# A layer of attention and quantised feed-forward: two-part fp16 projections, maxima of head 0 among the projections, resident values, an earlier shift

## The chip, the cores and the metric

One core of one Trainium2 chip. The metric is the device time of one execution in microseconds (us), the median of three runs. The engines are PE (TensorE), DVE (VectorE), ACT (ScalarE), POOL (GpSimd) and SP (SyncE, which issues all the DMAs here).

## The reference

```python
xn = layernorm(x)                              # x: [4, 2048, 256]
q, k, v = xn @ w_q.T, xn @ w_k.T, xn @ w_v.T   # 16 heads of 16
attn = (softmax(q @ k.T / 4) @ v) @ w_o.T      # per batch and head
x_q = mxfp4(xn, delta_act)                     # blocks of 32, scale a power of two times a factor
w_q4 = mxfp4(weight, delta_w)
out = x + attn + (x_q @ w_q4.T + bias)
```

All of it in float32.

## The kernel before, in words

The work is 64 pairs of batch and head, g = 0 to 63, and 16 chunks n of 512 tokens, four to a batch. It runs in stages.

**Projections** (16 chunks; the four of batches 1 and 2 in a hardware loop). For each chunk DVE takes statistics (`stats_of`, L937), ACT the deviation (L582), DVE normalises (L949), PE transposes x by an fp32 identity (L688) into PSUM, and ACT (L616) and DVE copy the turned x back. For each of four blocks j (two of q, two of k) PE multiplies in fp32 (L715) into one of two banks, ACT takes the high fp16 part with a scale (L609), and DVE the low fp16 part from the same bank (L1000); SP stores both. PE then makes the values (L723), ACT copies them into `vbuf` with columns of ones beside them (32 columns a head, 16 of them values), and SP stores them to DRAM. SP loads chunk n+2 at the top of chunk n (L323), behind the last store of chunk n-1; DVE takes the statistics of chunk n+1 at the top of chunk n. In the first chunks DVE and ACT also quantise the weight of the linear part.

**Prologue of maxima.** Exact maxima of each row of scores are needed before the exponentials. A unit is a pair (tile of 128 queries, half p of the keys): two matmuls of 512 columns (`row_scores`, L741) into a bank pair of `ps_m`, and one reduction on DVE (L1037). Head g's maxima are taken LEAD = 7 tiles ahead, so before head 0 there are 23 tiles, 46 units. Between them DVE computes the parameters of all the tiles of the quantised product (`tile_params`, L1024 to L1032). POOL splits the maxima into two fp16 parts (`split_shift`), PE transposes them (L749), ACT copies them (L640) and SP writes them as two rows beside head 0's q (L385): the shift.

**Main loop**, 64 heads of 16 steps t. The order on PE is written out in `head`: four score matmuls (L804) on rows 0 to 49, each followed by a maxima matmul for a later head (L741) on rows 64 to 111, which run side by side in the array; and two half steps of values (`values`, L769), each four column tiles of 32 columns in fp32 (`vop`, loaded for each head, L346) over 256 columns of the exponentials (ACT, L650). Inside it stand the tile of the quantised product (L779, L787), the shift of head g+1 (after step 11), and for heads from 16 on two half products of the output (L794). PE waits at the top of a head for its loads and for its shift.

SP's order in `head`: f_x (L416), the attention rows and sums of head g-1 (L392, L395), its sums reloaded for a reciprocal on DVE at step 4 (L1062), the loads of head g+3 (L343, L346), the inverses, one tile of normalised output (L432, L435), in heads 60 and 63 the loads for the tail (L443 the rows, L446 the inverses broadcast), then the shift of head g+1 (L385), then the store of an output tile (L453).

**Tail.** The last batch's output is made at the end: POOL normalises the rows that were loaded, the last head's quotient is turned by DVE, PE multiplies by wo, DVE adds, SP stores.

POOL clears buffers at the start (`vbuf` to ones, the 32 rows of ones of `kop`, `o_quot`), and in the main loop quantises the tiles (L494).

Of the kernel before, what the change touches and what calls it, by code (L numbers as in the profile page):

```python
# [7 lines left out]
F32 = mybir.dt.float32  # L27
BF16 = mybir.dt.bfloat16
F16 = mybir.dt.float16
# [5 lines left out]
P = 128  # L35
# [26 lines left out]
SHIFT_UNIT = 2.0 ** 15  # L62
SLOTS = 4
LEAD = 7
LOAD = 16 * (4 * NPR + 1)
VE = 2 * HD
# [30 lines left out]
def build(nc, x, wqkT, wqk_rows, wvT, woT, weight, bias, delta_w, delta_act, out):  # L97
# [4 lines left out]
    values_dram = nc.dram_tensor("values", [B * H, P, KB * VE], F32).ap()  # L102
# [4 lines left out]
    with ExitStack() as ctx:  # L107
# [13 lines left out]
        wqk = sb("wqk", [P, KK, 2 * D])  # L121
        wv = sb("wv", [P, KK, D])
        w_row = sb("w_row", [P, 4, D])
        r_amax = sb("r_amax", [P, 4])
        r_exp = sb("r_exp", [P, 4], I32)
        r_half = sb("r_half", [P, 2], I32)
        r_bits = sb("r_bits", [P, 4], I32)
        qk_scale = sb("qk_scale", [P, 4])
# [6 lines left out]
        w_raw = sb("w_raw", [P, 2, D])  # L135
# [6 lines left out]
        w_xs = sb("w_xs", [P, 2, D])  # L142
        w_mag = sb("w_mag", [P, 2, D])
        w_rest = sb("w_rest", [P, KK, D])
        w_parts = sb("w_parts", [P, 3, KK, D], BF16)

        x_in = sb("x_in", [P, 2, TC, D])
# [3 lines left out]
        rstd4 = sb("rstd4", [P, TC])  # L151
        tile_amax = sb("tile_amax", [P, NG, NBLK])
        tile_pow = sb("tile_pow", [P, NG, NBLK])
        params = sb("params", [P, NG, NPAR])
        xn = sb("xn", [P, 2, TC, D])
        xT = sb("xT", [P, 2, KK, QC])
        split = sb("split", [P, 4, 2, QC], F16)
        vbuf = sb("vbuf", [P, 2, H, TC, VE])

        qop = sb("qop", [P, SLOTS, S], F16)  # L160
        kop = sb("kop", [P, SLOTS, S], F16)
        vop = sb("vop", [P, SLOTS, KB, VE])
        probs = sb("probs", [P, PROBS, NJ, QC])
        maxes = sb("maxes", [P, 2, KB, 2])
# [9 lines left out]
        o_quot = sb("o_quot", [P, QC // 32, 32])  # L174
        o_norm = sb("o_norm", [P, QC])
# [17 lines left out]
        a_tail = sb("a_tail", [P, KK, S])  # L193
        y_tail = sb("y_tail", [P, KB, D])
        inv_tail = vbuf[:].rearrange("p a h t e -> p (a h t e)").rearrange("p (k s) -> p k s", k=KK)
# [11 lines left out]
        def shift_bank(g):  # L207
            return ps_s[0:2 * KB, RING[g, "shift", 0, 0][0] if g >= 0 else 0, 0:P // 2].bitcast(F16)
# [5 lines left out]
        s_wl = sem("projection_weights_loaded")  # L214
        s_w = sem("linear_weights_loaded")
        s_wn = sem("weight_rows_loaded")
        s_qs = sem("qk_scale_step")
        s_ones = sem("key_ones_ready")
        s_wd = sem("w_dve_step")
# [10 lines left out]
        s_xT0 = sem("xT_first_half_ready")  # L230
        s_xT1 = sem("xT_second_half_ready")
        s_pj = sem("projection_ready")
        s_c1 = sem("high_part_ready")
        s_c2 = sem("low_part_ready")
# [3 lines left out]
        s_vst = [sem(f"values_stored{p}") for p in range(2)]  # L238
# [20 lines left out]
        s_rst = sem("inverses_stored")  # L259
        s_fx = [sem(f"f_x_loaded{p}") for p in range(2)]  # L260
# [60 lines left out]
        def _(sp):  # L321
# [5 lines left out]
            sp.dma_start(wqk[:], wqkT.rearrange("(k p) n -> p k n", p=P)).then_inc(s_wl, 16)  # L327
            sp.dma_start(w_row[:], wqk_rows.rearrange("(j p) i -> p j i", p=P)).then_inc(s_wn, 16)
            load_chunk(1, 1)
            sp.dma_start(wv[:], wvT.rearrange("(k p) n -> p k n", p=P)).then_inc(s_wl, 16)  # L330
            for dst, src in ((w_raw[:], weight.rearrange("(o p) i -> p o i", p=P)),
                             (w_delta[:], delta_w.rearrange("(o p) b -> p o b", p=P)),
                             (act_scale[:, 0:1], delta_act.rearrange("(a n) -> a n", a=1).to_broadcast([P, 1])),
                             (wo[:], woT.rearrange("(k p) n -> p k n", p=P)),
                             (bias_b[:], bias.rearrange("(a n) -> a n", a=1).to_broadcast([P, D]))):
                sp.dma_start(dst, src).then_inc(s_w, 16)

            def load_head(b, h, s):

                for op, which, parts in ((qop, 0, Q_PARTS), (kop, 1, K_PARTS)):  # L340
                    for top in (0, MAX_ROW):
                        for r, part in enumerate(parts):
                            sp.dma_start(op[top + r * HD:top + (r + 1) * HD, s, :],  # L343
                                         parts_dram[bass.ds(b, 1), which, part, bass.ds(h * HD, HD), :]
                                         .rearrange("b p t -> (b p) t")).then_inc(s_ld[s], 16)
                sp.dma_start(vop[:, s].rearrange("p k e -> p (k e)"),  # L346
                             values_dram[bass.ds(b * H + h, 1)].rearrange("g p e -> (g p) e")
                             ).then_inc(s_ld[s], 16)

            def batch(b, last):  # L350
                for c in range(CPB):
                    n = b * CPB + c
                    if not (last and c >= CPB - 2):
                        sp.wait_ge(s_xn, TC * (n + 1))
                        load_chunk(n + 2, c % 2)
                    for j in range(4):
                        sp.wait_ge(s_c2, 4 * n + j + 1)
                        half = (j % 2) * P
                        sp.dma_start(parts_dram[bass.ds(b, 1), j // 2, :, half:half + P, c * QC:(c + 1) * QC]
                                     .rearrange("b c p t -> p (b c) t"), split[:, j]).then_inc(s_pst[j], 16)  # L360
                    sp.wait_ge(s_ve, 2 * (n + 1))
                    sp.dma_start(values_dram[bass.ds(b * H, H), :, c * TC * VE:(c + 1) * TC * VE]
                                 .rearrange("h p e -> p h e"),
                                 vbuf[:, c % 2].rearrange("p h t e -> p h (t e)")).then_inc(s_vst[c % 2], 16)
                    if last:
                        load_head(0, c, c)

            batch(0, False)
            with sp.Fori(1, B - 1) as b:
                batch(b, False)  # L370
            for j in range(4):
                sp.wait_ge(s_pst[j], 16 * CPB)
            for p in range(2):
                sp.wait_ge(s_vst[p], 16 * CPB // 2)
            sp.wait_ge(s_ones, 1)
            batch(B - 1, True)
            for j in range(4):
                sp.wait_ge(s_pst[j], 16 * NCH)
            for p in range(2):
                sp.wait_ge(s_vst[p], 16 * NCH // 2)  # L380
# [6 lines left out]
            sp.dma_start(f_x[:, 0], xf_dram[FIRST_TILE * P:(FIRST_TILE + 1) * P, :]).then_inc(s_fx[0], 16)  # L387
            load_shift(0, 0)
# [22 lines left out]
            def head(g):  # L411
# [9 lines left out]
                if g and g + SLOTS - 1 < NG:  # L421
                    sp.wait_ge(s_pv, g)
                    load_head((g + SLOTS - 1) // H, (g + SLOTS - 1) % H, (g - 1) % SLOTS)
                if g:
                    store_inverses(g - 1)
                if g >= H:
# [22 lines left out]
                if g < NG - 1:  # L449
                    load_shift(g + 1, (g + 1) % SLOTS)  # L450
# [21 lines left out]
        def _(pool):  # L472
            for k, m in enumerate((identf, identb, identh)):
                pool.memset(m[:], 0.0).then_inc(s_const, 1)
                pool.wait_ge(s_const, 2 * k + 1)
                pool.affine_select(out=m[:], in_=m[:], compare_op=ALU.not_equal, fill=1.0, base=0,
                                   pattern=[[-1, P]], channel_multiplier=1).then_inc(s_const, 1)
            pool.memset(eps_col[:], EPS).then_inc(s_const, 1)
            pool.memset(o_quot[:], 0.0).then_inc(s_const, 1)
            pool.memset(vbuf[:], 1.0).then_inc(s_const, 1)  # L480
            pool.wait_ge(s_const, 9)
            pool.memset(kop[32:MAX_ROW, :, :], SHIFT_UNIT).then_inc(s_ones, 1)

# [86 lines left out]
            pool.wait_ge(s_ta, 3)  # L570
            pool.wait_ge(s_oi, 1)
# [5 lines left out]
        def _(act):  # L577
            act.wait_ge(s_const, 9)

# [15 lines left out]
            def copy_xT(n, par):  # L595
                act.wait_ge(s_tp, 2 * n + 1)
                act.activation(xT[:, par, 0], ps_m[:, 0, 0], ACT.Copy).then_inc(s_xT0, 1)

            deviation(0)
            copy_xT(0, 0)  # L600
            act.wait_ge(s_qs, 8)

            def batch(b, last):
                for c in range(CPB):
                    n = b * CPB + c
                    for j in range(4):
                        act.wait_ge(s_pj, 4 * n + j + 1)
                        act.wait_ge(s_pst[j], 16 * n)
                        act.activation(split[:, j, 0], ps_s[:, j % 2], ACT.Copy,  # L609
                                       scale=qk_scale[:, j:j + 1]).then_inc(s_c1, 1)  # L610
# [499 lines left out]
```

## Time and profile before

| | |
|---|---|
| runs | 2771.73, 2770.47, 2766.03 us; median 2770.47 |
| profiled execution | 2769.16 us, span 2767.4 us |
| PE busy | 2684.7 us, 97% |
| DVE busy | 2519.8 us, 91% |
| ACT busy | 2394.1 us, 87% |
| POOL busy | 834.4 us, 30% |
| maxima on DVE, L1037 | 2048 of 1214 ns |
| exponentials on ACT, L650 | 4096 of 595 ns |
| values on PE, L769 | 16384 of 391 ns (four run side by side) |
| DMA | 158.93 MB, mean 57 GB/s |

Matmul durations overlap, as matmuls are pipelined; a busy share of PE is no share of its peak. The granted clock (PEclk) is 1.00 at 2.4 GHz and 0.50 at 1.2 GHz. An idle time is named after what ended it. An engine that is busy all through a stage bounds it, if what it does can't move; a stage without such an engine is bound by waits.

### The profile page before, as it was taken

What the parts mean: (1) busy time and instruction counts of PE and PEld (TensorE: products, weight loads), DVE (VectorE), ACT (ScalarE), POOL (GpSimd) and SP (SyncE); (2) the same over time, 40 slices, a digit from 0 to 9 for tenths busy, and PEclk for the clock granted to TensorE, in tenths of its full rate; (3) what the DMA queues carried; (4) which work ended last, traced back from release to release, by engine and by line L of the source; (5) the groups of instructions that cost most, each with busy time, mean ns of one, the idle gap of its engine ahead of it and who ended that gap; (6) DMA issues with size and microseconds to landing.
All of it is one profiled execution on the core that took longest, in us unless ns stands there. A gap on an engine that the chain in (4) does not pass through costs nothing.

```text
span 2767.4 us, 64186 instructions
## 1 busy us (share of the span) xinstructions
PE 2684.7 (97%) x26052; PEld 796.6 (29%) x26052; DVE 2519.8 (91%) x2570; ACT 2394.1 (87%) x4584; POOL 834.4 (30%) x1314
## 2 busy tenths in 40 slices
PE   7998999999999999999999999999999999999898
PEld 4551222222222222222222222222222222222223
DVE  7769999999999999999999999999999999999871
ACT  3331999999999999999999999999999999999895
POOL 1001322233332333323333233323333233332341
PEclk9995999999999999999999999999999999999999
DMA  5782011111111111111111111111111111111201
GB/s 181 223 237 61 23 41 38 41 32 32 39 40 42 50 39 44 50 52 48 36 46 52 52 42 40 48 52 49 39 46 48 52 45 40 46 52 51 76 18 54
DMA packets 169050, 158.93 MB, mean 57 GB/s; under 512 B 43483, under 2 KB 143195, under 8 KB 168279
## 3 DMA queue, kind: packets, MB, share of 16 engines
q1 hardware_dynamic: 168759, 154.88, 19.6%
q8 instruction: 204, 3.34, 0.5%
q14 instruction: 87, 0.71, 0.1%
HBM read 102.89 MB, written 51.23 MB: 56 GB/s over the span
## 4 chain that ended last, share of the span: by engine, by line
PE 90%; ACT 5%; DVE 3%; SPq 1%; issue 1%; DMA 0%; POOL 0%; POOLq 0%; DVEq 0%; ACTq 0%
PE ps_o L769 41%; PE ps_s L804 36%; PE ps_s L715 3%; ACT probs L650 3%; PE ps_s L794 2%; PE ps_m L741 2%; DVE maxes L1037 2%; PE ps_s L787 2%; PE ps_m L723 1%; ACT o_raw L635 1%; PE ps_s L779 1%; SPq L343 1%; PE ps_m L860 0%; PE ps_s L749 0%; PE ps_m L688 0%
## 5 line engine op out<-in xcount | busy, mean ns | idle before, releaser
L1037 DVE TENSOR_REDUCE maxes<-ps_m 128x1 f32<-128x1024 f32 x2048 | 2351.7, 1214 | 107.8 <-PE ps_m L741 107.8
L650 ACT ACTIVATE probs<-ps_s 128x512 f32<-128x512 f32 x4096 | 2215.8, 595 | 159.3 <-PE ps_s L804 118.8
L769 PE MATMUL ps_o<-probs,vop 128*32 128x256 f32 x16384 | 1297.3, 391 | 0.0
L741 PE MATMUL ps_m<-kop,qop 48*128 48x512 f16 x4096 | 1270.0, 387 | 13.5 <-DVE maxes L1037 10.4
L804 PE MATMUL ps_s<-qop,kop 50*128 50x512 f16 x4096 | 1247.6, 382 | 29.5 <-ACT probs L650 21.4
L769 PEld LDWEIGHTS ps_o<-probs,vop 128*32 128x32 f32 x16384 | 330.0, 108 | 760.0 <-issue 386.2
L804 PEld LDWEIGHTS ps_s<-qop,kop 50*128 50x128 f16 x4096 | 251.6, 93 | 897.5 <-ACT probs L650 751.2
L488 POOL TENSOR_SCALAR shift_unit<-negmax 128x16 f32<-128x16 f32 x64 | 13.0, 203 | 904.2 <-DVE negmax L1042 904.2
L741 PEld LDWEIGHTS ps_m<-kop,qop 48*128 48x128 f16 x4096 | 241.7, 94 | 76.7 <-DVE maxes L1037 67.8
L538 POOL TENSOR_TENSOR f_sum<-f_sum,f_quant 128x256 f32<-128x256 f32 x48 | 34.8, 724 | 530.8 <-ACT f_quant L661 530.8
L715 PE MATMUL ps_s<-xT,wqk 128*128 128x512 f32 x256 | 117.9, 608 | 8.2 <-DVE split L1000 5.5
L609 ACT ACTIVATE split<-ps_s,qk_scale 128x512 f16<-128x512 f32 x64 | 43.9, 686 | 74.8 <-PE ps_s L715 70.0
L1000 DVE SCALAR_TENSOR_TENSOR split<-ps_s,qk_scale,split 128x512 f16<-128x512 f32 x64 | 48.0, 751 | 50.4 <-ACT split L609 48.5
L538 POOL TENSOR_TENSOR y_tail<-f_sum,f_quant 128x256 f32<-128x256 f32 x16 | 11.6, 724 | 241.2 <-ACT f_quant L661 241.2
L560 POOL TENSOR_TENSOR o_tile<-f_sum,f_second 128x256 f32<-128x256 f32 x48 | 34.9, 728 | 151.7 <-ACT f_second L671 151.5
L513 POOL TENSOR_SCALAR f_c<-f_c 128x256 f32<-128x256 f32 x64 | 69.4, 1084 | 0.0
L516 POOL TENSOR_SCALAR f_c<-f_c 128x256 f32<-128x256 f32 x64 | 68.5, 1071 | 0.0
L515 POOL TENSOR_SCALAR f_c<-f_c 128x256 f32<-128x256 f32 x64 | 68.5, 1070 | 0.0
L715 PEld LDWEIGHTS ps_s<-xT,wqk 128*128 128x128 f32 x256 | 47.5, 193 | 69.2 <-issue 43.9
L794 PE MATMUL ps_s<-wo,a_tile 128*128 128x256 f32 x192 | 67.1, 431 | 0.0
L723 PE MATMUL ps_m<-wv,xT 128*128 128x256 f32 x256 | 57.9, 379 | 0.0
L640 ACT ACTIVATE shift_rows<-ps_s 32x128 f16<-32x128 f16 x64 | 16.2, 253 | 44.4 <-PE ps_s L749 44.4
(112 smaller groups left out, 1140.8 us busy)
## 6 DMA issues: line engine op xcount, KB each, us to landing
qop<-parts SPq DMA_DIRECT2D x384, 64.0 KB, 2.2
kop<-parts SPq DMA_DIRECT2D x384, 64.0 KB, 2.2
parts<-split SPq DMA_DIRECT2D x64, 256.0 KB, 3.6
values<-vbuf SPq DMA_DIRECT2D x16, 1024.0 KB, 5.9
vop<-values SPq DMA_DIRECT2D x64, 256.0 KB, 2.8
x_in<-x SPq DMA_DIRECT2D x16, 512.0 KB, 6.6
f_x<-x SPq DMA_DIRECT2D x64, 128.0 KB, 2.1
attn<-o_raw SPq DMA_DIRECT2D x252, 32.0 KB, 1.7
```

Source lines behind the costliest of these rows:

```text
L513: pool.tensor_scalar(f_c2[:], f_c2[:], HALF_STEP, -HALF_STEP, ALU.add, ALU.add).then_inc(s_fp, 1)
L515: pool.tensor_scalar(f_c4[:], f_c4[:], ONE_STEP, -ONE_STEP, ALU.add, ALU.add).then_inc(s_fp, 1)
L516: pool.tensor_scalar(f_c6[:], f_c6[:], TWO_STEP, -TWO_STEP, ALU.add, ALU.add).then_inc(s_fp, 1)
L650: act.activation(probs[:, (KB * g + t) % PROBS, j], score_bank(g, t, j), ACT.Exp, scale=SCALE).then_inc(s_pr, 1)
L715: mm = pe.matmul(ps_s[:, j % 2], wqk[:, k, j * P:(j + 1) * P], xT[:, c % 2, k], start=(k == 0), stop=(k == KK - 1))
L723: mm = pe.matmul(ps_m[:, 1, t // 2, (t % 2) * D:(t % 2 + 1) * D], xT[:, c % 2, k, t * P:(t + 1) * P], wv[:, k], start=(k == 0), stop=(k == ...
L741: mm = pe.matmul(ps_m[:, p, c], qop[MAX_ROW:MAX_ROW + KR, s, tile * P:(tile + 1) * P], kop[MAX_ROW:MAX_ROW + KR, s, (2 * p + c) * QC:(2 * ...
L769: mm = pe.matmul(ps_o[32 * j:32 * j + VE, cols], vop[:, g % SLOTS, t], probs[:, (KB * g + t) % PROBS, j, cols], start=(t == 0 and half == ...
L787: mm = pe.matmul(sum_bank(g, "quant"), f_qT[:, k], w_parts[:, w, k], start=(k == 0 and w == 0), stop=(k == KK - 1 and w == 2))
L794: pe.matmul(sum_bank(g, what), a_tile[:, k], wo[:, k], start=True, stop=True).then_inc(done, 1)
L804: pe.matmul(score_bank(g, t, j), kop[0:KS, u, t * P:(t + 1) * P], qop[0:KS, u, j * QC:(j + 1) * QC], start=True, stop=True).then_inc(s_sc, 1)
L1037: dve.tensor_reduce(maxes[:, par, tile, p:p + 1], ps_m[:, p], AX.XY, ALU.max).then_inc(s_mx, 1)
```

## The change

The projections' operands become pairs of fp16 parts, each with a power of two as scale. The rows of w_q, w_k and w_v are loaded in one DMA, scaled on DVE and ACT, transposed on PE, and split into a high part (ACT) and a low part (DVE). x is normalised on POOL now, transposed as before, and split by ACT (high) and DVE (low). A block is six fp16 products of 512 columns, a half of the values twelve of 256. The low part of q and k is made by taking off the high part in PSUM with one more matmul and copying the rest on ACT. Values are copied into `vall`, which stays on chip: the stores, the loads and the 32-column layout go (17 columns now). The hardware loops are written out. 44 of the 46 units of the prologue run inside chunks 5 to 15, four to a chunk, on one bank pair; the loads of heads 0 to 3 are spread over chunks 4, 6, 8 and 10. DVE takes the statistics of chunk n+2 in chunk n. The ones of `kop` are written by DVE in chunks 0 to 3, the clearing of `o_quot` stands in the tail. The shift of head g+1 stands ahead of the tail loads. Several buffers share space.

```diff
-VE = 2 * HD
+VE = HD + 1
...
@@ SP @@
+            for n in range(NCH):
+                if n + 2 < NCH:
+                    sp.wait_ge(s_xn, TC * (n + 1))
+                    load_chunk(n + 2, n % 2)
+                early = (n - CPB) // 2
+                for j in range(4):
+                    store_part(n, j)
+                    if n >= CPB and (n - CPB) % 2 == 0 and early < SLOTS:
...
+                        load_part(early, early, j)
+                    if n == NCH - 1 and j == 1:
...
+                        load_shift(0, 0)
...
+                if g < NG - 1:
+                    load_shift(g + 1, (g + 1) % SLOTS)
                 if last and u in (0, SLOTS - 1):
...
-                if g < NG - 1:
-                    load_shift(g + 1, (g + 1) % SLOTS)
                 if g >= H:
                     sp.wait_ge(s_xe, f + 1)
...
@@ POOL @@
+            def normalise(n):
+                pool.wait_ge(s_st, 10 * (n + 1))
+                pool.wait_ge(s_rs, n + 1)
...
+                for t in range(TC):
+                    par = params[:, n * TC + t]
+                    pool.tensor_scalar(xn[:, n % 2, t], x_in[:, n % 2, t], par[:, 1:2], par[:, 0:1], ALU.add, ALU.mult
+                                       ).then_inc(s_xn, 1)
...
+            pool.memset(o_quot, 0.0).then_inc(s_oz, 1)
...
@@ ACT @@
+            for n in range(NCH):
+                high(n, 0)
+                if n:
+                    low(n - 1, 3)
+                if n + 1 < NCH:
+                    high_x(n + 1, 0)
+                else:
+                    copy_shift(0)
+                high(n, 1)
+                low(n, 0)
+                copy_v(n, 0)
+                high(n, 2)
+                if n + 2 < NCH:
+                    deviation(n + 2)
+                low(n, 1)
+                if n + 1 < NCH:
+                    high_x(n + 1, 1)
+                high(n, 3)
+                low(n, 2)
+                copy_v(n, 1)
...
+            act.wait_ge(s_pa, 5)
...
@@ PE @@
+            def project(n, j):
+                if j == 0:
+                    pe.wait_ge(s_xlo, 2 * (n + 1))
+                if 4 * n + j >= BANKS:
+                    pe.wait_ge(s_c2, 4 * n + j - BANKS + 1)
+                products = [(k, w, xp) for k in range(KK) for w, xp in ((0, 0), (0, 1), (1, 0))]
...
+            def take_off(n, j):
+                pe.wait_ge(s_c1, 4 * n + j + 1)
+                pe.matmul(projection_bank(n, j), minus_unit[:], split[:, j, 0], start=False, stop=True,
+                          skip_group_check=True).then_inc(s_dj, 1)
...
+            def fill(n, i):
+                unit = FILL_UNITS * (n - FILL_CHUNK) + i
...
+                if unit:
+                    pe.wait_ge(s_mx, unit)
+                for c in range(2):
+                    row_product(ps_m[:, 0, c], tau // KB, tau % KB, p, c)
...
+            for n in range(NCH):
...
+                project(n, 0)
+                if n:
+                    take_off(n - 1, 3)
+                if filling:
+                    fill(n, 0)
+                if more:
+                    transpose_x(n + 1, 0)
+                else:
+                    transpose_shift(0)
+                project(n, 1)
+                take_off(n, 0)
+                project_values(n, 0)
+                if filling:
+                    fill(n, 1)
+                project(n, 2)
+                take_off(n, 1)
+                if more:
+                    transpose_x(n + 1, 1)
...
+                if filling:
+                    fill(n, 2)
+                project(n, 3)
+                take_off(n, 2)
+                project_values(n, 1)
+                if filling:
+                    fill(n, 3)
...
-                    mm = pe.matmul(ps_o[32 * j:32 * j + VE, cols], vop[:, g % SLOTS, t],
+                    mm = pe.matmul(ps_o[32 * j:32 * j + VE, cols], value_rows(g, t),
...
@@ DVE @@
+            for n in range(NCH):
+                filling = n >= FILL_CHUNK
+                if filling:
+                    take_fill(n, 0)
+                if n + 2 < NCH:
+                    stats_of(n + 2)
+                if n < SLOTS:
+                    dve.memset(kop[32:MAX_ROW, n], SHIFT_UNIT).then_inc(s_ones, 1)
+                if n + 1 < NCH:
+                    low_x(n + 1, 0)
+                if filling:
+                    take_fill(n, 1)
+                    take_fill(n, 2)
+                if n + 2 < NCH:
+                    chunk_params(n + 2)
+                if n + 1 < NCH:
+                    low_x(n + 1, 1)
+                    amax_of(n + 1)
+                if n + 2 == NCH:
+                    tile_params()
+                if filling:
+                    take_fill(n, 3)
+                    if FILL_UNITS * (n - FILL_CHUNK + 1) == 2 * KB:
+                        negate_max(0, 0)
+                if 0 < n < FILL_CHUNK:
+                    (weight0, weight1, weight2, weight3)[n - 1]()
```

## Rows read from the trace of the kernel before

**Rows 1.** Windows: us; length, busy us (instructions) by engine, PEclk, DMA share, GB/s
```profile
119.00:210.80 91.80, 88.77 (x309) 52.40 (x307) 57.83 (x149) 35.93 (x62) 0.00 (x0) 1.00 0.80 237
210.80:268.40 57.60, 45.15 (x92) 5.95 (x93) 56.50 (x51) 1.89 (x3) 9.20 (x16) 0.53 0.22 65
268.40:309.00 40.60, 39.84 (x365) 9.66 (x367) 38.31 (x35) 35.39 (x67) 12.09 (x20) 0.87 0.02 5
309.00:346.50 37.50, 37.22 (x395) 10.04 (x393) 36.70 (x35) 35.67 (x69) 11.00 (x18) 1.00 0.13 38
2538.50:2577.20 38.70, 38.18 (x401) 10.51 (x397) 36.90 (x35) 36.24 (x71) 13.11 (x22) 1.00 0.17 47
2577.20:2623.00 45.80, 38.31 (x402) 10.60 (x399) 37.75 (x35) 36.70 (x71) 13.84 (x22) 0.97 0.44 113
2623.00:2663.70 40.70, 40.13 (x397) 10.70 (x397) 36.42 (x34) 35.88 (x70) 15.78 (x15) 0.95 0.06 13
```
**Rows 2.** Timeline of projections: start, us, engine, line, op, out<-in, xcount [idle before <-releaser]
```profile
19.23 9.12 PE L715 MATMUL ps_s<-xT,wqk 128*128 128x512 f32 x16 [2.49 <-DVE xT L990]
...
105.98 7.23 PE L715 MATMUL ps_s<-xT,wqk 128*128 128x512 f32 x16
...
110.33 0.75 DVE L1000 SCALAR_TENSOR_TENSOR split<-ps_s,qk_scale,split 128x512 f16<-128x512 f32 x1 [0.88 <-ACT split L609]
...
113.04 1.04 PE L688 MATMUL ps_m<-identf,xn 128*128 128x128 f32 x8
...
113.83 0.59 ACT L616 ACTIVATE xT<-ps_m 128x512 f32<-128x512 f32 x1
```
**Rows 3.** Timeline of PE in head 0, two neighbouring score products
```profile
279.91 0.39 PE L804 MATMUL ps_s<-qop,kop 50*128 50x512 f16 x1
...
280.13 0.38 PE L804 MATMUL ps_s<-qop,kop 50*128 50x512 f16 x1
```
**Rows 4.** Timeline of SP and DVE in chunk 13
```profile
183.77 0.43 SPq L323 DMA_DIRECT2D x_in<-x  x1
...
188.47 1.40 DVE L940 BATCH_NORM_STATS2 bn<-x_in 128x6 f32<-128x256 f32 x4 [3.85 <-DMA x_in<-x]
```
**Rows 5.** The tile x_in, its sixteen loads
```profile
DMA to landing us min/median/max: 3.6/6.6/7.1
```
**Rows 6.** Timeline of DVE in the prologue
```profile
244.66 7.13 DVE L1037 TENSOR_REDUCE maxes<-ps_m 128x1 f32<-128x1024 f32 x6
...
254.06 0.42 DVE L1024 TENSOR_SCALAR tile_pow<-tile_amax 128x512 f32<-128x512 f32 x1
...
255.71 3.35 DVE L1032 RECIPROCAL params<-tile_amax 128x512 f32<-128x512 f32 x1
```
**Rows 7.** Windows around two falls of the granted clock, columns as in rows 1
```profile
214.20:255.00 40.80, 35.82 (x70) 4.52 (x70) 40.73 (x38) 0.00 (x0) 0.62 (x3) 0.50 0.22 65
...
2617.20:2620.60 3.40, 0.00 (x0) 0.00 (x0) 0.00 (x0) 0.00 (x0) 0.00 (x0) 1.00 0.37 116
2620.60:2627.40 6.80, 4.41 (x28) 0.83 (x28) 2.45 (x2) 2.17 (x4) 0.00 (x0) 0.50 0.10 39
```
**Rows 8.** Line L769, 500 to 503 us: ns least/median/most, first to last start
```profile
L769 PE MATMUL ps_o<-probs,vop x20: 379/379/403, 499.7 to 502.7; 128*32 128x256 f32 x20
L769 PEld LDWEIGHTS ps_o<-probs,vop x10: 106/109/110, 499.9 to 502.5; 128*32 128x32 f32 x10
```
**Rows 9.** Group of lines by form: weight loads, projections: busy, mean ns | idle before
```profile
L723 PEld LDWEIGHTS ps_m<-wv,xT 128*128 128x128 f32 x256 | 47.5, 190 | 6.3 <-issue 0.5
```
**Rows 10.** Timeline of DVE and SP in head 60, and the chain's piece after it
```profile
2590.51 0.24 DVE L1062 RECIPROCAL o_recip<-o_sum 128x16 f32<-128x16 f32 x1
...
2596.27 0.46 SPq L443 DMA_DIRECT2D a_tail<-attn  x1
...
2605.06 0.67 SPq L385 DMA_DIRECT2D qop<-shift_rows  x1
...
2616.02 6.97 issue
```

More of the change, by code:

```diff
@@ L350, in batch @@
[L350 to L380, printed above, removed]
+            def load_part(g, s, quarter):
+                b, h = g // H, g % H
+                op, which, parts = ((qop, 0, Q_PARTS), (kop, 1, K_PARTS))[quarter // 2]
+                top = (0, MAX_ROW)[quarter % 2]
+                for r, part in enumerate(parts):
+                    sp.dma_start(op[top + r * HD:top + (r + 1) * HD, s, :],
+                                 parts_dram[b:b + 1, which, part, h * HD:(h + 1) * HD, :]
+                                 .rearrange("b p t -> (b p) t")).then_inc(s_ld[s], 16)
@@ new lines, in _ @@
+            for k in range(KK):
+                act.wait_ge(s_wtp, k + 1)
+                act.activation(w_split[:, 0, k, 0:2 * D], ps_m[:, 0, k], ACT.Copy).then_inc(s_wh, 1)
+            deviation(1)
+            act.wait_ge(s_wtp, KK + 1)
+            act.activation(w_split[:, 0, :, 2 * D:WD], ps_s[:, 2].rearrange("p (k n) -> p k n", k=KK), ACT.Copy
+                           ).then_inc(s_wh, 1)
+            for n in range(NCH):
[18 more added lines that the diff above has]
+                copy_v(n, 1)
+                if n == 0:
+                    factors()
@@ L631, in copy_values @@
+            low(NCH - 1, 3)
             def copy_values(g):
@@ new lines, in take_off, with project_values @@
+            def take_off(n, j):
+                pe.wait_ge(s_c1, 4 * n + j + 1)
+                pe.matmul(projection_bank(n, j), minus_unit[:], split[:, j, 0], start=False, stop=True,
+                          skip_group_check=True).then_inc(s_dj, 1)
+            def project_values(n, i):
+                if 2 * n + i:
+                    pe.wait_ge(s_ve, 2 * n + i)
+                products = [(k, xp, w) for k in range(KK) for xp, w in ((0, 0), (0, 1), (1, 0))]
+                for t in range(2):
+                    tile = slice((2 * i + t) * P, (2 * i + t + 1) * P)
+                    for m, (k, xp, w) in enumerate(products):
+                        mm = pe.matmul(value_bank()[:, t * D:(t + 1) * D], xT[:, n % 2, xp, k, tile],
+                                       w_split[:, w, k, 2 * D:WD], start=(m == 0), stop=(m == len(products) - 1))
+                mm.then_inc(s_vp, 1)
@@ L1052, in head @@
+            for unit in range(FILLED, 2 * (KB + LEAD)):
+                take_max(unit, unit // 2 // KB % 2, unit // 2 % KB, unit % 2, unit % 2)
             def head(g):
```

495 lines of the change are left out of this document (253 added, 242 removed).

## The prediction

> **What bounds the kernel now.** I read the stages first, with the busy time of each engine in a window. The projections (the 91.8 us shown are eight chunks) keep PE busy for 88.77 us while DVE has 57.83 and ACT 35.93: PE bounds, at 11.5 us a chunk. In the 57.6 us of the prologue of maxima DVE is busy for 56.50 us, PE for 45.15 at a granted clock of 0.53, and ACT does nothing. A full-speed head takes 37.5 us without the half products of the output and 38.7 with them, PE busy to within 0.5 us and DVE to within 0.8 or 1.8. Head 0 takes 40.6 us at a mean clock of 0.87, head 60 takes 45.8 and head 61 40.7 at 0.95 [rows 1]. So there are four places: projections, prologue, the steady heads, and the two slow heads near the end.
>
> **The prologue and the projections.** PE begins the first projection at 19.23 us. A chunk's sixteen q/k products (fp32) take 7.23 us, a low part on DVE .75, eight transposes 1.04, and an ACT copy of 128x512 .59 [rows 2]. After the change PE works in f16; the nearest price is the issue distance of two score products, 512 columns, f16, 280.13 - 279.91 = .22 us [rows 3]. A chunk is then 24 x .22 = 5.3, values 24 x .11 = 2.6 (256 columns, half of it), four take-offs .9, transposes .9 to 1.0: 9.7 us. Four fill units add 4 x 2 x .22 = 1.8: 11.5 to 11.7 us.
>
> Something else is late before PE is. SP issues the load of chunk n+2 after the last store of chunk n-1, whose low part ACT makes only inside chunk n, behind the first high copy. DVE's statistics of chunk n+2 now stand ahead of the low part of x for chunk n+1 (before, they were those of n+1, loaded a chunk earlier), and `project(n+1, 0)` waits for that. So each chunk holds a whole load, in series. In chunk 13 of the kernel before, where the same DVE instruction is met by a late load, 188.47 - 183.77 = 4.70 us pass from issue to statistics, with DVE idle 3.85 for it [rows 4]; over sixteen loads the landing takes 3.6, 6.6 and 7.1 us (least, median, most) [rows 5], the median behind stores of values that the change takes away. I take 4.4 after the issue's end, near the row of chunk 13, where loads of head 0 ran too; the ends are 3.6 and 6.6.
>
> The chunk by rows: six products to their end 1.5, high copy .6, low copy .6 (2.8 with hand-overs), store and load issued .45 (3.25), landed 7.65, statistics 1.4 and .45 for aggregates (9.5), then without fills deviation, low and high copies on ACT 1.4 and the last low part of x .75 with hand-overs: 11.8 to 12. With fills: low part of x .75 (10.2), a maximum 1.2 (11.5; six of the prologue took 7.13 us, [rows 6]), PE's second fill .5, a projection 1.3, a take-off .2, half the values 1.3, the third fill .5, with its hand-overs: 15.6. POOL's normalising (four passes a chunk), DVE's amax and ACT's copies lie under that wait. Three more DMA issues ahead of the load in chunks 5, 7, 9 and 11 add .9 each; chunk 5 also waits for head 0's rows, 1.6 altogether.
>
> The start: DVE gains two low parts of x and three of the weights, five by .75, and a scaling of 128x1024, 1.5, together 5 us; it hands the first normalising to POOL, and POOL's long memset of key ones no longer runs beside the start. I leave 19 us, bounds 14 and 24 (all that is added, either way). Then chunk 0 11.5, chunks 1 to 3 39 (the key ones, now DVE memsets, and the weight steps), chunk 4 12, chunks 5 to 13 145, chunk 14 12. Chunk 15 with two left-over units is 18.5: the tile parameters, 254.06 to 259.06 = 5.0 us [rows 6], hold the last maximum of chunk 14 and with it PE (a fill waits for the maximum before it, and the next projection stands behind it on PE; elsewhere that is the 1.2 above). ACT's new wait for these parameters ends earlier than PE's for that maximum: nothing. Head 0 would start at 257.
>
> To this I add the clock. In the prologue, with PE stopping for DVE at each pair, the granted clock stood at 0.50 for 40.8 us; near the end PE did nothing from 2616.0, was still granted 1.00 up to 2620.6, then 0.50 for 6.8 us [rows 7]. That cost head 61 2.0 us (40.7 less 38.7, [rows 1]). PE's stop in a fill chunk, some 3.6 us, is about half that pause, so a fall is likely, not sure: ends 0 and 5.3 us a chunk (every product on the chain at half clock: 1.5 + .5 + 1.3 + .2 + 1.3 + .5). I take 2.0 in each of nine chunks, the one measured case: 18. Head 0 starts at 275 instead of 268.4: **+6.6**. The Trainium skill (TensorE: Matmul & The Clock Gate, Loop structure matters more than you think) says that a wait for a DMA between bursts of matmuls makes each burst run at the lower clock; by it the sum would have 48 in place of 18, a rival below.
>
> Head 0 itself ran its first 10.6 us at half clock; coming from busy chunks it is granted full clock: **-2** (0 to -3.1, the whole difference to 37.5 [rows 1]).
>
> **The steady heads.** Each half step starts with a group of four column tiles that load weights of 32 columns of values. The first matmul of such a group takes 403 ns instead of 379, and its weight load 109 ns [rows 8]; the load of 128 columns takes 190 [rows 9]. Slope (190 - 109)/96 = .85 ns a column, so 17 columns save 13 ns. 2048 half steps x 13 = 27 us if all is exposed; but heads 0 to 15 have DVE busy for 36.70 of 37.50, and its maxima don't shorten, so there I take .1 us a head, and .2 in the 48 others, where DVE has 1.8 idle: 1.6 + 9.6 = **-12** (0 to -27). A load of 256 KB less a head costs SP .45 and frees queue time, both under 37 us of work: nothing.
>
> **The end.** Head 60 issues four tail loads from 2596.27, and head 61's shift only behind them, at 2605.06; PE stands from 2616.02 for 6.97 us [rows 10], and the clock falls: 7.0 + 2.0 = 9 is what an early shift takes away. But the tail loads now begin near 2605.8 (SP waits for the shift's rows) and drain, as before, for some 26 us (from 2596 to the shift's landing at about 2622.7), to 2632. Head 60's sums, stored near 2620.7 for head 61, come behind them, as the shift did, and the reload of the sums lands near 2634; DVE wants them 13.3 us into a head (2590.51 against 2577.2), so at 2629.2. DVE then holds its maxima for 5 us and PE for 4.5, with 1.5 for the clock: net **-3** (0 to -9). The Trainium skill (DMA: Bandwidth & Descriptors, Why a DMA increments its semaphore by 16 and not by 1) says that a DMA uses no more engines than divide its outer size, the lowest-numbered first; by it the sums in four rows use four engines that the wide tail loads use as well, which gives the -3; with engines of their own it would be -9. In the tail POOL's clearing of the quotient now stands on the chain: **+.6**.
>
> Sum: 6.6 - 2 - 12 - 3 + .6 = -9.8; the profiled execution took 2769.16 us, so 2759. The median of the runs shown is 1.3 above it, so this is 11.5 us (0.4%) faster. A measurement tells 0.2%, 5.5 us, from no change.
>
> **Rivals.** *PE sets the pace*: if the load hides, chunks are 10.5 and 11.7 us, head 0 starts near 19 + 53 + 129 + 6 = 207, and the time is 2759 - 68 = 2691. Against it: the landing would have to be near 0, and the least of sixteen is 3.6 [rows 5]. .07.
> *No fall of the clock*: 2759 - 18 = 2741. For it: 4.6 us of idleness were granted 1.00 before the fall [rows 7]. .18.
> *The load lands late*, the slower side: the place is DVE's wait ahead of the low part of x in thirteen chunks. At the median, 6.6, each is 2.2 longer: +29, 2788. It decides from about 5.3 us, (2770.5 - 2759)/13 = .9 above mine. For it: the store of parts and the head loads stand ahead in the queue; against it: 1 MB of values is gone. .16.
> *Each burst at half clock*: 18 becomes 48: 2789. Against it: with stops this short the projections of before kept 1.00 [rows 1]; for it the prologue [rows 7]. .06.
> *Seventeen columns are no quicker* (the change does not do this part: the 24 ns are the hand-over from the score products and not the load): 2771. .08.
>
> **How the numbers follow.** My case has .45 and by its own terms lies in 2746 to 2774. The range 2730 to 2788 leaves out the first rival, the last half of the late load and most of the half-clock bursts, below 2 in 10. Faster by over 0.2% (below 2765): .07 + .18 + .34 of mine + .02 of the others = .61. Within 0.2%: .09 of mine, .07 of the columns' rival, .04 of the late load = .20. Slower: .19.
>
> **What the profile will show.** Right: chunks 5 to 13 of some 15 to 18 us with DVE idle for x in each, a granted clock below 1 there, head 0 starting at 265 to 285 at full clock; head 60 of 38.7 and head 61 of 43 to 45 with DVE idle ahead of the reciprocal; heads shorter by .1 and .2. Wrong: chunks near 11.7 (first rival); full clock in the fill chunks (second); heads 0 to 15 shorter by .4 or more, so that maxima were not the cap; head 61 without a stall.

## The result and the profile after

The changed kernel takes 2764.89 us (median), the one before 2771.65 in the same series: a ratio of 0.9972, interval [0.9958, 0.9985], 6.8 us by the medians. Forecast were 2759 and 11.5 us less. The profiled execution took 2764.78 us (span 2762.9), 4.4 less than that of before; the parts below are of these two. A head's or a chunk's length is counted here from its first score product or first projection product to the next one's.

| part | before | after | difference | forecast |
|---|---|---|---|---|
| start of head 0 | 268.5 | 276.4 | +7.9 | +6.6 |
| head 0 | 40.30 | 41.33 | +1.0 | -2 |
| heads 1 to 15, each | 37.56 | 37.49 | -1.1 in all | -1.6 |
| heads 16 to 59, each | 38.75 | 38.53 | -9.6 in all | -9.6 |
| heads 60, 61, 62 | 45.79, 40.72, 38.40 | 38.54, 46.98, 38.11 | -1.3 | -3 |
| head 63 and tail | 65.3 | 63.8 | -1.5 | +.6 |

First, windows of the changed kernel: chunks 7, 8 and 12, the first 10.5 us of head 0, heads 60 and 61 (columns as in [rows 1]).

```profile
124.94:145.65 20.71, 15.00 (x69) 6.94 (x69) 9.21 (x18) 6.91 (x14) 2.16 (x4) 0.84 0.33 93
145.65:160.37 14.72, 12.21 (x69) 6.16 (x69) 9.21 (x18) 6.91 (x14) 1.83 (x4) 1.00 0.39 117
214.25:230.47 16.22, 13.83 (x69) 6.77 (x69) 9.21 (x18) 6.92 (x14) 2.16 (x4) 0.89 0.29 100
276.40:286.90 10.50, 8.60 (x42) 1.71 (x44) 8.42 (x8) 7.52 (x14) 8.08 (x11) 0.57 0.12 40
2575.47:2614.01 38.54, 38.08 (x402) 9.93 (x399) 36.95 (x35) 36.30 (x71) 13.14 (x22) 1.00 0.36 88
2614.01:2660.99 46.98, 40.04 (x401) 9.90 (x398) 37.32 (x35) 36.41 (x71) 16.34 (x16) 0.93 0.19 44
```

On these engines chunks 7 and 8 hold the same instructions, but chunk 7 takes 6 us longer, and of the two only it loses clock (0.84). No engine is busy through a chunk: 12.2 us of PE in 14.7, 9.2 of DVE. So a wait bounds, and the timeline of chunk 7 names it (SP, DVE and PE):

```profile
127.97 1.92 SPq L353 DMA_DIRECT2D kop<-parts  x3
...
129.94 0.42 SPq L334 DMA_DIRECT2D probs<-x  x1
...
135.02 1.40 DVE L1047 BATCH_NORM_STATS2 bn<-probs 128x6 f32<-128x256 f32 x4 [6.60 <-DMA probs<-x]
...
138.87 1.03 PE L801 MATMUL ps_m<-kop,qop 48*128 48x512 f16 x2 [5.71 <-DVE maxes L1111]
139.83 2.74 PE L766 MATMUL ps_s<-a_tail,w_split 128*128 128x512 f16 x6
```

(`probs` is where x_in lies now.) DVE waits 6.6 us for a load that SP issues 5.0 us into the chunk, after three loads of head 1. PE stands for 5.7, and the next six products take 2.74 us instead of 1.47: half clock, as in [rows 7]. The length of the pause alone does not settle what the clock does: in chunks 6, 8, 10, 12 and 13 PE stands at the same place for 2.4 to 2.6 us each time, and the granted clock is 0.90, 1.00, 1.00, 0.89 and 1.00. From issue to statistics 5.1 us pass, 4.7 in [rows 4]. Over all sixteen loads the tile's view has a median of 3.9 where [rows 5] have 6.6:

```profile
DMA to landing us min/median/max: 3.6/3.9/6.6
```

Ahead of the first product of chunk 5 and behind its first block PE stands twice; the prediction has only the second wait (timeline of PE). By the count above the first lies at the end of chunk 4:

```profile
89.23 1.98 PE L766 MATMUL ps_s<-a_tail,w_split 128*128 128x512 f16 x6 [4.19 <-DVE w_parts L1041]
...
96.07 1.03 PE L801 MATMUL ps_m<-kop,qop 48*128 48x512 f16 x2 [4.44 <-DMA kop<-parts]
```

In chunk 15 the tile parameters hold PE as forecast (timeline of PE, [rows 6] have the parameters; 18.9 us for the chunk and the last units, 18.5 forecast):

```profile
263.24 0.60 PE L801 MATMUL ps_m<-kop,qop 48*128 48x512 f16 x2 [4.08 <-DVE maxes L1111]
```

All chunks 0 to 15: 11.7; 14.0, 13.8, 14.0; 15.8; 19.4, 16.3, 20.7, 14.7, 19.5, 14.7, 19.7, 16.2, 14.9; 12.1; 18.9.

At head 0's start PE stops twice for DVE's maxima (timeline of PE). From 270.0 to 276.4 the granted clock is 1.00; the head's first products still have full length (.37), those from 278.08 on .60:

```profile
276.17 0.59 PE L801 MATMUL ps_m<-kop,qop 48*128 48x512 f16 x2 [1.09 <-DVE maxes L1111]
276.41 0.37 PE L911 MATMUL ps_s<-qop,kop 50*128 50x512 f16 x1
...
278.08 0.61 PE L801 MATMUL ps_m<-kop,qop 48*128 48x512 f16 x1 [0.89 <-DVE maxes L1111]
```

The line of values, in the same 3 us as [rows 8], now has weight loads of 95 ns instead of 109, and a slowest product of 392 instead of 403:

```profile
L876 PEld LDWEIGHTS ps_o<-probs,vall x24: 92/95/98, 500.2 to 502.4; 128*17 128x17 f32 x24
L876 PE MATMUL ps_o<-probs,vall x24: 379/384/392, 500.2 to 502.6; 128*17 128x256 f32 x24
```

In head 61 the stall has changed its place. The chain (first fence) goes through the store of sums, and DVE (second, timeline) waits for their reload:

```profile
2618.48 14.12 DMA sums<-o_raw
...
2632.62 1.53 DMA o_sum<-sums
```

```profile
2634.17 0.25 DVE L1186 RECIPROCAL o_recip<-o_sum 128x16 f32<-128x16 f32 x1 [6.87 <-DMA o_sum<-sums]
```

The store that stands behind the tail loads lands at about 2632.6; I had written 2632 for the end of those loads, and 2634 for the reload. DVE came to it at 2627.3, two microseconds before my 2629.2, since head 60 begins earlier and heads are shorter.

### The profile page after: what moved, and what is told of

The parts are those of the page before. It is cut to its first block, busy times and chain, and to the rows that moved or that the text cites. A ratio compares the mean times of both kernels' runs of the same rounds, so it can differ in the third digit from the quotient of the medians.

```text
span 2762.9 us, 64436 instructions
## 1 busy us (share of the span) xinstructions
PE 2652.4 (96%) x26384; PEld 749.0 (27%) x26384; DVE 2471.1 (89%) x2453; ACT 2432.2 (88%) x4669; POOL 861.8 (31%) x1380
## 4 chain that ended last, share of the span: by engine, by line
PE 88%; ACT 5%; DMA 3%; DVE 2%; issue 1%; POOL 1%; SPq 0%; POOLq 0%; DVEq 0%; ACTq 0%
PE ps_o L876 40%; PE ps_s L911 36%; PE ps_m L801 3%; ACT probs L703 3%; PE ps_s L901 2%; PE ps_s L766 2%; DMA probs<-x 2%; PE ps_s L894 2%; ACT o_raw L693 1%; PE ps_m L784 1%; PE ps_s L886 1%; DVE bn L1047 1%; DMA sums<-o_raw 1%; DVE maxes L1111 0%; DVE a_tail L1072 0%
## 5 line engine op out<-in xcount | busy, mean ns | idle before, releaser
L801 PE MATMUL ps_m<-kop,qop 48*128 48x512 f16 x4096 | 1255.9, 383 | 45.2 <-DVE maxes L1111 40.5
L876 PE MATMUL ps_o<-probs,vall 128*17 128x256 f32 x16384 | 1273.1, 385 | 0.0
L911 PE MATMUL ps_s<-qop,kop 50*128 50x512 f16 x4096 | 1248.3, 382 | 19.3 <-ACT probs L703 16.8
L911 PEld LDWEIGHTS ps_s<-qop,kop 50*128 50x128 f16 x4096 | 258.7, 93 | 912.6 <-ACT probs L703 768.8
L876 PEld LDWEIGHTS ps_o<-probs,vall 128*17 128x17 f32 x16384 | 280.3, 95 | 760.6 <-issue 385.5
L628 ACT ACTIVATE split<-ps_s 128x512 f16<-128x512 f32 x64 | 38.2, 597 | 94.7 <-PE ps_s L766 94.7
L766 PE MATMUL ps_s<-a_tail,w_split 128*128 128x512 f16 x384 | 104.7, 413 | 15.7 <-DVE a_tail L1072 9.4
L491 POOL TENSOR_SCALAR a_tail<-probs,params 128x256 f32<-128x256 f32 x64 | 35.5, 569 | 204.1 <-DVE params L1059 190.3
L1047 DVE BATCH_NORM_STATS2 bn<-probs 128x6 f32<-128x256 f32 x64 | 22.5, 414 | 61.5 <-DMA probs<-x 61.5
L766 PEld LDWEIGHTS ps_s<-a_tail,w_split 128*128 128x128 f16 x384 | 36.4, 103 | 67.7 <-issue 23.1
L894 PE MATMUL ps_s<-w_parts,f_qT 128*128 128x256 bf16 x384 | 53.0, 274 | 0.0
```

What stands on the lines that cost most here:

```text
L766: mm = pe.matmul(projection_bank(n, j), w_split[:, w, k, j * P:(j + 1) * P], xT[:, n % 2, xp, k], start=(i == 0), stop=(i == len(products) ...
L801: mm = pe.matmul(bank, qop[MAX_ROW:MAX_ROW + KR, s, tile * P:(tile + 1) * P], kop[MAX_ROW:MAX_ROW + KR, s, (2 * p + c) * QC:(2 * p + c + 1 ...
L876: mm = pe.matmul(ps_o[32 * j:32 * j + VE, cols], value_rows(g, t), probs[:, (KB * g + t) % PROBS, j, cols], start=(t == 0 and half == 0), ...
L894: mm = pe.matmul(sum_bank(g, "quant"), f_qT[:, k], w_parts[:, w, k], start=(k == 0 and w == 0), stop=(k == KK - 1 and w == 2))
L911: pe.matmul(score_bank(g, t, j), kop[0:KS, u, t * P:(t + 1) * P], qop[0:KS, u, j * QC:(j + 1) * QC], start=True, stop=True).then_inc(s_sc, 1)
L1047: dve.bn_stats(bn[:, t], x_in[:, n % 2, t]).then_inc(s_st, 1)
```

## The experiments

All are edits of the changed kernel, except where said. Their medians are of different series, in which the kernel before had 2771.4 to 2772.9, so medians of two series can differ by 1.5 us with the same kernel. Where little is at stake the lengths from the trace count.

**The load of x earlier.**

```diff
-                if n + 2 < NCH:
-                    sp.wait_ge(s_xn, TC * (n + 1))
-                    load_chunk(n + 2, n % 2)
+                if n == 0:
+                    sp.wait_ge(s_xn, TC)
+                    load_chunk(2, 0)
...
                     store_part(n, j)
+                    if j == 1 and n + 3 < NCH:
+                        sp.wait_ge(s_xn, TC * (n + 2))
+                        load_chunk(n + 3, (n + 1) % 2)
```

> The load of x is issued half a chunk earlier (after the second part store of the chunk before, instead of after the fourth); nothing else changes. Theory A (the load stands in series in each chunk): chunks 5 to 13, now 14.7 to 20.7 us, fall to 12 to 13 and chunks 1 to 3 to 12, DVE's idle time for x goes, the granted clock stays at 1.00 in them, and head 0 starts near 220 instead of 276: about 2710 us. Rival B (the fills' wait for DVE's maxima, or the half clock, sets the chunk): chunks stay above 14 us, head 0 starts after 255, above 2745 us.

2712.52 us, ratio 0.9773 [0.9731, 0.9814]; head 0 starts at 223.6. Chunks 6 to 14 take 12.14 or 12.15 us each, chunks 1 to 3 10.4, 9.6 and 9.8. In a window over five chunks PE is never idle and keeps its clock:

```profile
120.00:180.00 60.00, 60.00 (x339) 30.66 (x338) 45.65 (x90) 33.44 (x65) 10.11 (x20) 1.00 0.50 154
```

So the serial load is shown to be the bound of the fill chunks, and with it out of the way PE sets the pace, 12.1 us where I had worked out 11.5 to 11.7. Only chunk 5 stays, at 20.0.

**Filler products in the wait**, first in all fill chunks, then in chunk 6 and later only:

```diff
+                if filling and n + 2 < NCH:
+                    pe.wait_ge(s_ve, 2 * n + 1)
+                    for i in range(18 if n % 2 and n < 12 else 8):
+                        pe.matmul(value_bank(), w_split[:, 0, 0, 0:P], xT[:, n % 2, 0, 0], start=True, stop=True)
                 if filling:
                     fill(n, 2)
```

> Matmuls of no use (18 in chunks 5, 7, 9 and 11, 8 in the other fill chunks up to 13, 512 columns, f16) are put ahead of the third fill, where PE stands idle for the load of x, so that PE is busy in the wait; they add about 3.9 and 1.7 us of PE's time to pauses of 5.7 and 2.5. Theory A (the fall of the clock after the pause costs some 2 us in each of chunks 5, 7, 9 and 11 and 1 in 6 and 12): granted clock near 1.00 in all fill chunks, head 0 earlier by 7 to 13 us, about 2756 us. Rival B (what runs at half clock lies off the chain): head 0 within 2 us of 276, 2765 us.

2763.04 us, head 0 at 273.2: between the two, though chunk 0, which the edit does not touch, had 14.5 us instead of 11.7 in this profile. Chunks 7, 9 and 11 fell to 16.5, 16.7 and 18.0, but chunk 5 rose to 24.2: its pause stands ahead of the first fill, not the third, so the filler added its whole length there. Without it in chunk 5:

> As the earlier filler run, but with none in chunk 5, where the pause stands ahead of the first fill (PE waits for the weight's parts and for head 0's rows) and the filler only added its own 3.9 us. Theory A (the fall of the clock costs chunks 7, 9 and 11 two to four us each): those chunks 16 to 18 us as in that run, chunk 5 back to 19 to 20, head 0 at 267 to 270, about 2757 us. Rival B (what the filler gains in one chunk is lost in the next): head 0 at 273 or later, 2762 us.

2755.63 us, ratio 0.9918 [0.9881, 0.9954]; head 0 at 266.5. Chunks 6 to 13 take 124.0 us instead of 136.7, and PE, which now does more in the same chunk, has its clock (chunks 7 and 8):

```profile
126.19:143.00 16.81, 16.10 (x87) 7.91 (x87) 9.22 (x18) 6.91 (x14) 2.16 (x5) 1.00 0.41 117
143.00:157.96 14.96, 13.94 (x78) 6.93 (x77) 9.21 (x18) 6.92 (x14) 2.16 (x5) 1.00 0.45 133
```

The load and the waits that bound are as they were (the one that is added, for the copy of the values, has long ended); only the pause is filled. So the fall of the clock costs some 12.7 us in these eight chunks; in five other profiles with their code unchanged they took 136.3 to 137.6. It is 3 to 4 us each in chunks 7, 9 and 11, 1.6 to 1.7 in 6 and 12, and nothing in 8, 10 and 13. I had taken 2.0 in each of nine. With full clock everywhere chunks 7, 9 and 11 stay 2.0 us longer than the even ones on the mean (16.7 against 14.7); the three issues ahead of their load take 1.4 of that here.

**The last three loads of a head behind the load of x.**

```diff
                     load_chunk(n + 2, n % 2)
+                if n > CPB and (n - CPB) % 2 == 1 and (n - CPB) // 2 < SLOTS:
+                    load_part((n - CPB) // 2, (n - CPB) // 2, 3)
...
-                        load_part(early, early, j)
+                        if j < 3:
+                            load_part(early, early, j)
```

> The last three loads of rows of heads 0 to 3 are issued behind the load of x of the next chunk instead of ahead of it. Theory A (their issue time of 1.9 us ahead of the load of x, with the clock's fall that the longer pause brings, makes chunks 5, 7, 9 and 11 19.4 to 20.7 us instead of 14.7): those chunks fall to 15 to 17, head 0 is earlier by 12 to 18 us, about 2750 us. Rival B (the twelve loads and the load of x share the queue's bandwidth, whatever their order): less than 1 us a chunk, head 0 within 4 us of 276.

2764.04 us, head 0 at 276.4, though chunk 0 had 2.6 us more than in the changed kernel's profile (in kernels with the same code there it takes 11.7 or some 14; its first products stand 216 ns apart in the changed kernel's profile and 427 in this one). Chunks 7, 9 and 11 fell to 17.8, 17.6 and 17.3, but chunks 8 and 10 rose from 14.7 to 16.5 and 16.4; chunks 6 to 13 sum to 132.7 instead of 136.7. Neither theory holds: the issue time matters (2 to 3 us in each odd chunk), but half of it comes back in the chunk after. There it is the clock: chunks 8 and 10 have 0.90 instead of 1.00, and PE is busy for 13.9 us in each instead of 12.2, nearly the length that they gained. That need not come from the edit: four of the other profiles have chunk 8 or 10 at 16.4 to 16.7 with the same code, also at 0.90.

**32 columns read again**, from the resident values:

```diff
-            return vall[:, g // H * KB + t, g % H]
+            first = ((g // H * KB + t) * H + g % H) * VE
+            return vall_all[:, first:first + 2 * HD]
```

> The values stay on chip, but each weight load of the values reads 32 columns (16 values, the ones, and 15 columns of the next head that nothing reads) as before the change. Theory A (the 15 columns less are what shortens the heads): heads 0 to 15 return from 37.49 to 37.56 us, heads 16 to 59 from 38.53 to 38.75, +10.7 us, about 2775.6. Rival B (the missing loads of 256 KB a head did it): heads stay at 37.49 and 38.53, 2765 us.

2777.86 us. Heads 1 to 15 take 37.57 us and heads 16 to 59 38.75, as before the change, with weight loads of 108 ns:

```profile
L879 PEld LDWEIGHTS ps_o<-probs,vall x24: 107/108/111, 500.1 to 502.3; 128*32 128x32 f32 x24
L879 PE MATMUL ps_o<-probs,vall x24: 378/392/405, 500.1 to 502.6; 128*32 128x256 f32 x24
```

The columns are the whole of what the steady heads gained: 10.9 us. That the loads of 256 KB are gone gives them nothing. The medians differ by 13.0; in this profile the start was 3.9 us longer, head 61 1.1 and the tail 3.2, which also differ between kernels with the same code there (below).

**The shift back behind the tail loads** (the lines of `load_shift` in their old place):

> The shift of the next head goes back behind the tail loads, all else as changed. Theory A (the reorder only moves the stall, from the shift of head 61 to the sums of head 60, and keeps 1 to 3 us of it): head 60 46 us, head 61 40.5, with no idle time of DVE ahead of the reciprocal in head 61: 1 to 3 us slower than the changed kernel, near 2767 us. Rival B (the reorder keeps the whole 7 to 9 us): near 2773 us.

2769.76 us. Heads 60 to 62 take 47.7, 41.4 and 38.1: 127.2 us, against 123.6 with the reorder. So by these two profiles it keeps 3.6 us, a little over theory A, and the rest has moved. In six other profiles with the reorder the three heads took 120.4 to 123.6, so what it keeps lies between 3.6 and 6.8 us.

**The tail loads split** between heads 57 and 60:

```diff
+                for at, first_head, end_head in ((NG - 2 * SLOTS + 1, 0, H // 2), (NG - SLOTS, H // 2, H - SLOTS),
+                                                 (NG - 1, H - SLOTS, H - 1)):
+                    if g == at:
...
```

> The four tail loads of head 60 are split: those of heads 48 to 55 (two DMAs) go in head 57, those of heads 56 to 59 stay in head 60. Theory A (what is left of the stall is the queue: 26 us of four loads, the sums' store behind them): each pair drains in some 13 us and is over before the next sums' store, 15 us after it; head 61 falls from 47.0 to 38.6 to 40, total near 2757.5 us. Rival B (DVE's wait comes from the sums' own way): head 61 stays above 44 us, total within 3 us of 2765.

Head 61 falls to 38.54 us, without any wait of DVE for the sums: their reload is issued 2.5 us after the store, where it was 14.1 (timeline of SP; above 2618.48 and 2632.62):

```profile
2618.49 0.56 SPq L394 DMA_DIRECT2D sums<-o_raw  x1
...
2620.96 0.42 SPq L402 DMA_DIRECT2D o_sum<-sums  x1
```

The profiled execution took 2757.81 us, 7.0 less than the changed kernel's; the median is 2762.42, 2.5 less, and its interval [0.9942, 0.9982] does not stand apart from [0.9958, 0.9985]. That the tail loads cause the stall is shown by this edit and the trace; how much of it each execution gets back is not. In this profile the tail took 65.3 us instead of 63.8, which takes back 1.5.

**Head 0's tile and table earlier** (the load of the first x tile in chunk 14, one small exponential ahead of the scores):

```diff
+            act.activation(held[:, 1:2], eps_col[:], ACT.Exp)
             act.wait_ge(s_pa, 5)
```

> Head 0's first x tile is loaded a chunk earlier, and ACT's table of exponentials is loaded by one small exponential ahead of head 0's first scores. Theory A (head 0 runs 10 us at half clock because its own first steps stop PE: the table load of 1.28 us and the late quantised tile): head 0 falls from 41.3 to 37.5 to 39.5 us, total 2 to 4 us less, near 2762. Rival B (the clock falls for the maxima that PE waits for at the end of chunk 15): head 0 stays above 40.5 us.

Head 0 takes 41.12 us, total 2767.97: theory A fell. The table was ready and PE still stopped 1.08 and .89 us for DVE's maxima at the head's start, with half clock from the second stop on. So the next run kept PE busy there:

```diff
+            def busy(products):
+                for i in range(products):
+                    pe.matmul(ps_o[:], identh[:], split[:, 0, 0], start=True, stop=True)
...
+                if unit > FILLED:
+                    pe.wait_ge(s_she, 1)
+                    busy(5)
...
+                    if not g and t < 2:
+                        busy(3)
```

(the last two lines after each pair of maxima in steps 0 and 1).

> Matmuls of no use are put where PE waits for maxima around head 0's start: five ahead of the last unit, three in each half of steps 0 and 1 of head 0 (.22 us each). Theory A (head 0's 10 us at half clock follow from these waits, since no values stand in its first two steps): granted clock 1.00 all through head 0, which falls from 41.3 to 37.5 to 39 us; total near 2762. Rival B (DVE's maxima and POOL's tile set head 0's length whatever the clock): the clock is full and head 0 stays above 40.5 us.

Head 0 takes 38.69 us, and its first 10.5 us, 0.57 above, have full clock:

```profile
281.24:291.74 10.50, 10.14 (x77) 2.83 (x80) 9.56 (x9) 9.23 (x17) 6.85 (x9) 1.00 0.05 15
```

Theory A holds for the head, 2.6 us. Which of the two stops brings the clock down is not separated, as products were put into both. The total, 2765.42, does not show it: the five products ahead of it stand on the chain (1.2 us), and chunks 0 to 13 were 3.3 longer in this profile (228.7 us against 225.4) with the same code.

**The parts together**: early load of x, split tail loads, head 0's tile and table.

> The early load of x, the split tail loads and the two steps for head 0 together. If the three gains lie in different stretches they add: 2712.5 less 7 for the tail and 2 to 4 for head 0, near 2703 us; if they share a wait, above 2708 us.

2703.65 us, ratio 0.9744 [0.9691, 0.9798]; its runs (2702.6 to 2704.6) lie below all those of the early load alone (2707.1 to 2714.6). Head 61 has 38.53 us, head 0 40.9. The gains of the load and of the tail add. Head 0 gave .4 us and not 2 to 4, head 61 8.4 and not 7, so that the sum came out near 2703 is in part luck. Then the fills from chunk 6 on, with the weight's steps where they were:

```diff
-FILL_CHUNK, FILL_UNITS = CPB + 1, 4
+FILL_CHUNK, FILL_UNITS = CPB + 2, 4
...
-                if n == FILL_CHUNK - 1:
+                if n == CPB:
```

> The run of all three parts, with the fills in chunks 6 to 15 only (40 units; six are left for the end instead of two). Theory A (chunk 5's 20 us are waits of the first fill, 4 us for the weight's parts and 4.5 for head 0's rows, that a later start hides): chunk 5 falls to 10 to 12 us, the four more units at the end cost 1.2 us each, 5 together: net 3 to 5 us faster than 2703.7, near 2700. Rival B (chunk 5 stays long for another reason): above 16 us, total 2706 or more.

2694.74 us, ratio 0.9707 [0.9661, 0.9753]: the best here, 78 us below the kernel before. Chunk 5 takes 9.5 us, chunk 4 10.0, chunks 6 to 14 12.1, and head 0 starts at 215.9. So both waits, the one at the end of chunk 4 and the one in chunk 5, were those of the first fill: without them the two chunks take 14.0 us less, and the end of chunk 15 with four more units 6.9 more.

## Why the prediction was right, and where not

The gain is mostly that of the columns, some 10.7 us by the table, less a start 7.9 later. Against the forecast the profiled executions miss by 3.0 us in head 0, 1.7 in heads 60 to 62 and 1.3 at the start, and by 2.1 the other way at the end. Two figures of the sum are off by themselves: 1.6 + 9.6 is 11.2 and not 12, so the terms give -9.0, 2760; and the 11.5 sets a forecast from the profiled execution against a median that lies 1.3 above it.

**The x load in series** was right as mechanism and in size. Where the filler run kept the clock, even chunks took 14.6 to 15.0 us and chunks 7, 9 and 11 16.5 to 16.8; the chain of rows gave 15.6, and 16.5 with three issues. The early load takes 53 us off the start of head 0. The landing that I took, 4.4, lies between the view's median of 3.9 and chunk 7's 4.7 after the issue's end; 6.6, the late rival, came up as the largest only.

**The uneven chunks** I had not seen. I gave .9 us for the three DMA issues in chunks 5, 7, 9 and 11; they take 1.4 to 1.9, and in chunks 7, 9 and 11 the clock costs 3 to 4 us more, while chunks 8, 10 and 13 pay nothing: the even chunks took 14.7 to 16.3 and chunks 7, 9 and 11 some 20. Chunks 5 to 13 with their clock took 156 us, forecast 145 + 18 = 163; chunks 1 to 4 were 57.6 instead of 51. That these errors nearly cancel, 276.4 against 275, is luck.

**The weight parts** were missing: PE's wait for them, once at the end of the projections, stands ahead of chunk 5 now. It is 4.2 us there, and the wait for the rows behind it 4.4 instead of 1.6.

**The clock in the fill chunks**: 12.7 us measured in eight chunks by filling the pause, 18 taken in nine; both my ends (0 and 48) are further off. Both sides of the guess stand in one execution: with nearly the same pause (2.4 to 2.6 us) chunks 8, 10 and 13 kept 1.00, chunks 6 and 12 fell to 0.90 and 0.89. The Trainium skill (TensorE: Matmul & The Clock Gate, Loop structure matters more than you think) says that a long wait for a DMA between matmuls makes those behind it run at the lower clock. Chunk 7, with a pause of 5.7 us, agrees for its first products after the pause; the prediction's 48 took it for every pause and every product on the chain, and neither holds here.

**Head 0** is the term that failed: -2 was forecast on the ground that it comes from busy chunks and so has full clock. It did come at full clock, and lost it within 1.7 us: in its first two steps, without values, PE stops for DVE. It ran 10.5 us at 0.57 and took 1.0 longer. Products put in these gaps give 38.69: it was the clock, lost at the stops of the last unit and of the head itself, while the chunks before had left it full.

**Seventeen columns**: 10.9 against 11.2, by the mechanism of the slope (13 ns forecast, 14 in the rows). How much of the 27 us would be exposed was a choice, .1 and .2 a head, that no row gave; .07 and .22 were measured, so that the size is in part luck. The smaller gain in heads 1 to 15 fits DVE as their cap, which no run tried.

**The end**: the stall was moved by the queue as forecast (2634 and 2634.17), but it was 6.9 us instead of 5, so 1.3 is left against the kernel before; against the kernel with the shift put back, 3.6. That the sums wait for the tail loads is shown (14.1 us from the store to the reload, 2.5 with the loads split); which DMA engines they share no run shows. In the tail the memset costs its .52 us on the chain, as forecast, but from POOL's last normalising to the end it is 1.1 us shorter (26.1 against 27.2). The chain of waits has it in the first 24 products of the tail, before and after:

```profile
2750.12 7.13 PE ps_m L860 x24
```

```profile
2747.33 5.45 PE ps_m L967 x24
```

In the windows the half clock lies on these products before (0.50 from 2750.3 to 2753.7) and mostly in the pause ahead of them after (0.70 from 2743.6 to 2747.0, then 1.00). The change did not bring this gain for good: the run with head 0's tile and table, with the same tail, had 6.97 us for these products and 65.3 for head 63 and tail.

The rival in which PE sets the pace, priced at 2691, was not this kernel. The kernel with only the load moved is the nearest to it and took 2712.52, with chunk 5 at 20.0 and the end as it was; 2694.74 needed the other parts too.

## What to carry to other kernels

When a stage is made shorter, write out the period of the new stage as a chain from one iteration's event to the next: a transfer that was issued "one iteration ahead" can come to stand in series when its consumer moves up, and no engine's busy share shows it. One issue moved by half an iteration was worth more here (52 us) than the whole change (7). A pause may cost a second time through the clock (chunk 12: 2.4 us of pause, and 1.6 us of slower products). Filler products in the pause measure that, as long as they end before the pause would; in chunk 5 they did not stand in the pause and only added their own length.

## What the runs showed of the hardware

Filling a pause of PE with products of no use made the same chunks 1.6 us shorter on the mean, and head 0 2.6 us shorter, though PE did more work in both. In one execution the same pause of 2.4 to 2.6 us left the granted clock at 1.00 in three chunks and went with 0.89 or 0.90 in two.

A store of the sums behind four tail loads was followed by its reload after 14.1 us, and after 2.5 us with two of these four moved to head 57. The stall behind the tail loads differed between kernels with the same code at that place: head 61 took 43.7 to 47.0 us, in profiles of the runs above.
